# Edge passes of a graph layer: three buffers of gathered rows, node rows in one transfer and two groups ahead

**Trace summary.** How to read it: one execution, slowest core, us unless ns; L and a number is a source line. 1 busy time by engine, 2 the same in 40 slices (tenths; PEclk the granted TensorE clock), 3 DMA queues, 4 the chain that set the end, 5 groups by cost and what they waited for, 6 DMA issues and landing times. The chain is left out here.

```text
span 2237.4 us, 51667 instructions
## 1 busy us (share of the span) xinstructions
PE 1942.1 (87%) x9037; PEld 1183.2 (53%) x9038; DVE 1575.1 (70%) x2630; ACT 1360.4 (61%) x4830; POOL 1180.6 (53%) x1200
## 2 busy tenths in 40 slices
PE   5889999999999998298899999999999944399996
PEld 2346555555555555144565555555555523366664
DVE  7668888888888878365888888888888847522221
ACT  1228887878788888222588888788888852121111
POOL 3246565665565655143656556555655524145554
PEclk9999999999999999599999999999999965599998
DMA  5668888888888887555888888888888857423332
GB/s 173 169 200 249 248 258 249 249 252 251 248 259 241 260 250 237 168 186 172 256 240 256 251 258 253 246 259 253 252 253 257 254 160 248 158 49 51 54 51 35
DMA packets 344473, 470.57 MB, mean 210 GB/s; under 512 B 66555, under 2 KB 279011, under 8 KB 344422
## 3 DMA queue, kind: packets, MB, share of 16 engines
q0 software_dynamic: 85632, 231.07, 38.0%
q1 hardware_dynamic: 257950, 238.12, 33.9%
q10 hardware_dynamic: 840, 0.83, 0.1%
HBM read 393.57 MB, written 94.38 MB: 218 GB/s over the span
## 5 line engine op out<-in xcount | busy, mean ns | idle before, releaser
L859 POOL DMA_INDIRECT e_work<-kv_table,e_si x880 | 897.9, 1020 | 605.4 <-PE e_ps_s L905 306.6
L878 PE MATMUL e_ps_e<-e_we,e_ft 112*128 112x256 f32 x3520 | 885.6, 395 | 67.4 <-DMA e_ft<-in_ft 38.8
L958 ACT ACTIVATE e_work<-e_work 128x64 f32<-128x64 f32 x3520 | 888.4, 335 | 11.3
L878 PEld LDWEIGHTS e_ps_e<-e_we,e_ft 112*128 112x128 f32 x3520 | 638.4, 191 | 290.1 <-issue 149.5
L1015 DVE TENSOR_TENSOR e_work<-e_work,e_ps_e 128x1024 f32<-128x1024 f32 x440 | 534.3, 1214 | 47.5 <-DMA e_work<-kv_table,e_si 46.4
L1026 DVE TENSOR_TENSOR e_prod<-e_work,e_ps_q 128x512 f32<-128x512 f32 x440 | 298.3, 678 | 96.9 <-issue 95.1
L890 PE MATMUL e_ps_q<-q,e_hotT 64*128 x880 | 308.0, 430 | 15.0 <-issue 12.4
L976 ACT COPY e_q_odd<-q 64x256 f32 x440 | 176.8, 402 | 221.2 <-issue 190.1
L905 PE MATMUL e_ps_s<-e_work,e_seg 128*64 128x264 f32 x1760 | 300.7, 421 | 11.7 <-issue 11.7
L893 PE MATMUL e_ps_q<-e_q_odd,e_hotT 64*128 64x256 f32 x880 | 308.2, 430 | 0.0
L1033 DVE TENSOR_REDUCE e_lg<-e_prod 128x8 f32<-128x512 f32 x440 | 299.7, 681 | 3.0
(11 more groups left out here) (260 smaller groups left out, 1436.1 us busy)
## 6 DMA issues: line engine op xcount, KB each, us to landing
e_ft<-in_ft SPq DMA_DIRECT2D x880, 112.0 KB
partials<-e_res SPq DMA_DIRECT2D x440, 132.0 KB
e_drow<-local_dst SPq DMA_DIRECT2D x176, 80.0 KB
e_work<-kv_table,e_si POOLq DMA_INDIRECT x880, 4.3
kv_table<-first_outs SPq DMA_DIRECT2D x25, 256.0 KB
kv_table<-middle_outs SPq DMA_DIRECT2D x25, 256.0 KB
w<-in_w1x SPq DMA_DIRECT2D x8, 512.0 KB, 9.9
w<-in_w2x SPq DMA_DIRECT2D x8, 512.0 KB, 9.5
```

Of the source, the lines that this page charges most:

```text
L859: nc.gpsimd.indirect_dma_start(work[:, par, i, p, KAT:SLOT], None, tables["kv"], bass.IndirectOffsetOnAxis(si[:, par, g:g + 1], 0), bounds ...
L878: mm = nc.tensor.matmul(ps_e[:, pair_slot(par, p), i], ft[:, par, i, p, c], we[:, c], start=(c == 0), stop=(c == 1))
L958: mul = nc.scalar.activation(row[:, h * HW:h * HW + C], row[:, VAT + h * C:VAT + (h + 1) * C], ACT.Copy, scale=row[:, h * HW + C:(h + 1) * ...
```

**Timings so far.**

| | us |
|---|---|
| time, median of 3 (2237.57 to 2241.49) | 2239.84 |
| the profiled execution, its own time | 2239.11 |
| its span | 2237.4 |
| TensorE busy | 1942.1 (87%) |
| VectorE busy | 1575.1 (70%) |
| ScalarE busy | 1360.4 (61%) |
| GpSimd busy | 1180.6 (53%) |
| TensorE idle ahead of `L878`, until features had landed | 38.8 |
| VectorE idle ahead of `L1015`, until gathered rows had landed | 46.4 |
| VectorE idle ahead of `L1072`, until node rows had landed | 88.6 |
| GpSimd idle ahead of `L859`, until TensorE's sums | 306.6 |

**Computes.**

```python
q, k, v = x @ Wq + bq, x @ Wk + bk, x @ Wv + bv          # per node, 4 heads of 64
e  = edge_attr @ We                                      # per edge, from 194 numbers
kj = k[src] + e
vj = v[src] + e
logits = einsum('ehc,ehc->eh', q[dst], kj) / sqrt(64)
ex  = exp(logits - segment_max(logits, dst)[dst])
a   = ex / segment_sum(ex, dst)[dst]
agg = segment_sum(vj * a, dst)                           # back to nodes
```

**Patch.**

`work` and `si` get three buffers (`RING = 3`), so a gather waits for the sums of three groups before instead of two. The node rows of a group come in one transfer over all 128 partitions, of 1,280 contiguous bytes each, instead of two over 64 partitions, and are issued two groups ahead, as the indices are. Features stay one group ahead. As pairs of buffers for the rest and threes for `work` meet only every six groups, the loop body holds six groups in place of two, and runs six times. The tile reads and the order of index, rows, features and stores on SyncE stay. The first three groups, not two, gather all their slots. Every engine's stage function gets `ring` and `third` as further arguments; those hunks only put `ring` for `par` and are left out here.

```diff
@@ -30,6 +30,7 @@
 LAST_NODE = NW * WIN - 1
 S = T + NW - 1
 G = 10
+RING = 3
 PAIRS = G // 2
 HALVES = S // G
 SC, SR = PAIRS, 2 * HALVES
@@ -174,10 +175,11 @@
         sem = semaphores(self.nc, self.ctx, nm + "load_")
         self.we = sb("we", [EDR, 2, D])
         self.ft = sb("ft", [EDR, 2, 2, PAIRS, 2, P])
-        self.si = sb("si", [P, 2, G], U32)
+        self.si = sb("si", [P, RING, G], U32)
         self.drow = sb("drow", [P, 2, PAIRS, P], BF16)
         self.s_w = sem("weights")
-        self.s_index, self.s_dr = ([sem(f"{n}{i}") for i in range(2)] for n in ("index", "drow"))
+        self.s_index = [sem(f"index{i}") for i in range(RING)]
+        self.s_dr = [sem(f"drow{i}") for i in range(2)]
         self.s_ft = [[sem(f"features{i}_{p}") for p in range(PAIRS)] for i in range(2)]
         return self
 
@@ -186,6 +188,9 @@
 
     def column(self, u, i, p):
         return u * G + i * PAIRS + p
+
+    def columns(self, u):
+        return slice(u * G, (u + 1) * G) if isinstance(u, int) else ds(u * G, G)
 
     def tile_of(self, sp, u, i, p):
         col = self.column(u, i, p)
@@ -193,15 +198,12 @@
         return sp.value_load(self.k["slots"][0:1, 0, col], min_val=0, max_val=T - 1)
 
     def rows_of_nodes(self, sp, u, par):
-        for i in range(2):
-            lo = self.column(u, i, 0)
-            rows = self.tables["local"][lo:lo + PAIRS] if isinstance(u, int) else self.tables["local"][ds(lo, PAIRS)]
-            sp.dma_start(self.drow[i * WIN:(i + 1) * WIN, par], rows[None].to_broadcast([WIN, PAIRS, P])
-                         ).then_inc(self.s_dr[par], 16)
-
-    def index(self, sp, u, par):
-        col = slice(u * G, (u + 1) * G) if isinstance(u, int) else ds(u * G, G)
-        sp.dma_start(self.si[:, par], self.k["src_col"][:, col]).then_inc(self.s_index[par], 16)
+        rows = self.tables["local"][self.columns(u)].rearrange("(i q) e -> i (q e)", i=2)
+        sp.dma_start(self.drow[:, par].rearrange("p q e -> p (q e)"),
+                     rows[:, None].to_broadcast([2, WIN, PAIRS * P])).then_inc(self.s_dr[par], 16)
+
+    def index(self, sp, u, ring):
+        sp.dma_start(self.si[:, ring], self.k["src_col"][:, self.columns(u)]).then_inc(self.s_index[ring], 16)
 
     def features(self, sp, u, par, p):
         for i in range(2):
@@ -256,7 +258,7 @@
                              "sources"))
         s_rows = [sem(f"rows{i}") for i in range(2)]
         CUT = 11
-        FIRST_SKIP = 2 * G // SC
+        FIRST_SKIP = RING * G // SC
 
         def at(j):
             return slice(j, j + 1) if isinstance(j, int) else ds(j, 1)
@@ -758,7 +760,7 @@
         s_w, s_index, s_dr, s_ft = loads.s_w, loads.s_index, loads.s_dr, loads.s_ft
         hotT = sb("hotT", [P, 2, PAIRS, P])
         q_odd = sb("q_odd", [P, PAIRS, D])
-        work = sb("work", [P, 2, 2, PAIRS, SLOT])
+        work = sb("work", [P, RING, 2, PAIRS, SLOT])
         prod = sb("prod", [P, 2, 2, D])
         lg, mT = sb("lg", [P, 2, H, G]), sb("mT", [4 * G, 2, P])
         diff = sb("diff", [P, H, G])
@@ -768,20 +770,25 @@
             sem(n) for n in ("e", "q", "eInSbuf", "prod", "logits", "turned", "scan", "maxT", "diff",
                              "expw", "seg", "hotT", "weighted", "sums", "res", "maxBack", "maxcol"))
         s_tpassed, s_ppassed, s_apassed, s_odd = sem("tpassed"), sem("ppassed"), sem("apassed"), sem("oddQueries")
-        s_g = [[sem(f"gathered{i}_{p}") for p in range(PAIRS)] for i in range(2)]
+        s_g = [[sem(f"gathered{i}_{p}") for p in range(PAIRS)] for i in range(RING)]
         s_st = [sem(f"stored{i}") for i in range(2)]
         block = ctx.enter_context(nc.Block())
 
         def stages(eng, stage):
 
-            stage(0, 0, 0, True, False)
-            stage(1, 1, 0, True, True)
-            stage(2, 0, 1, True, True)
-            with eng.Fori(1, HALVES // 2 - 1) as i:
-                stage(i * 2 + 1, 1, i, True, True)
-                stage(i * 2 + 2, 0, i + 1, True, True)
-            stage(HALVES - 1, 1, HALVES // 2 - 1, True, True)
-            stage(HALVES, 0, HALVES // 2, False, True)
+
+            LOOPS = (HALVES - RING) // (2 * RING)
+            for u in range(RING):
+                stage(u, u % 2, u // 2, u % RING, u // RING, True, u > 0)
+            with eng.Fori(0, LOOPS) as it:
+                for u in range(RING, 3 * RING):
+                    stage(it * (2 * RING) + u, u % 2, it * RING + u // 2, u % RING, it * 2 + u // RING, True, True)
+            for u in range(RING + 2 * RING * LOOPS, HALVES):
+                stage(u, u % 2, u // 2, u % RING, u // RING, True, True)
+            stage(HALVES, HALVES % 2, HALVES // 2, HALVES % RING, HALVES // RING, False, True)
+
+        def behind(ring, n):
+            return (ring - n) % RING
 
         def is_last(u):
             return isinstance(u, int) and u == HALVES - 1
@@ -819,12 +826,20 @@
                 rows = tables["part"][lo:lo + P] if isinstance(u, int) else tables["part"][ds(lo, P)]
                 sp.dma_start(rows, res[:, par, p]).then_inc(s_st[par], 16)
 
-            def stage(u, par, half2, has_a, has_c):
+            def stage(u, par, half2, ring, third, has_a, has_c):
                 if has_c:
 
                     sp.wait_ge(s_ee, u * PAIRS)
+                if isinstance(u, int) and u == 0:
+                    loads.index(sp, 1, 1)
+                    loads.rows_of_nodes(sp, 1, 1)
+                if not isinstance(u, int) or u + 2 < HALVES:
+                    loads.index(sp, u + 2, behind(ring, 1))
+                    sp.wait_ge(s_hotT, u + 1)
+                    loads.rows_of_nodes(sp, u + 2, par)
                 if has_a and not is_last(u):
-                    load_next(u, par)
+                    for p in range(PAIRS):
+                        loads.features(sp, u + 1, 1 - par, p)
                 if has_c and not early(u, 2):
                     for p in range(PAIRS - 2, PAIRS):
                         store(u - 2, par, p)
@@ -832,12 +847,6 @@
                     for p in range(PAIRS - 2):
                         store(u - 1, 1 - par, p)
 
-            def load_next(u, par):
-                loads.index(sp, u + 1, 1 - par)
-                loads.rows_of_nodes(sp, u + 1, 1 - par)
-                for p in range(PAIRS):
-                    loads.features(sp, u + 1, 1 - par, p)
-
             stages(sp, stage)
             for p in range(PAIRS - 2, PAIRS):
                 store(HALVES - 1, 1, p)
@@ -846,20 +855,20 @@
 
         @block.gpsimd
         def _(pool):
-            def stage(u, par, half2, has_a, has_c):
+            def stage(u, par, half2, ring, third, has_a, has_c):
                 if not has_a:
                     return
-                wait_alone(pool, s_index[par], half2 * 16 + 16, s_ppassed)
+                wait_alone(pool, s_index[ring], third * 16 + 16, s_ppassed)
                 for p in range(PAIRS):
-                    if not early(u, 2):
-
-                        wait_alone(pool, s_sum, u * PAIRS + (p + 1 - 2 * PAIRS), s_ppassed)
+                    if not early(u, RING):
+
+                        wait_alone(pool, s_sum, u * PAIRS + (p + 1 - RING * PAIRS), s_ppassed)
                     for i in range(2):
                         g = i * PAIRS + p
-                        nc.gpsimd.indirect_dma_start(work[:, par, i, p, KAT:SLOT], None, tables["kv"],
-                                                     bass.IndirectOffsetOnAxis(si[:, par, g:g + 1], 0),
+                        nc.gpsimd.indirect_dma_start(work[:, ring, i, p, KAT:SLOT], None, tables["kv"],
+                                                     bass.IndirectOffsetOnAxis(si[:, ring, g:g + 1], 0),
                                                      bounds_check=NP - 1, oob_is_err=False
-                                                     ).then_inc(s_g[par][p], 16)
+                                                     ).then_inc(s_g[ring][p], 16)
 
             stages(pool, stage)
 
@@ -1007,23 +1016,23 @@
 
         @block.vector
         def _(v):
-            def join(u, par, half2, p):
-
-                v.wait_ge(s_g[par][p], half2 * 32 + 32)
+            def join(u, par, ring, third, p):
+
+                v.wait_ge(s_g[ring][p], third * 32 + 32)
                 v.wait_ge(s_e, u * PAIRS + (p + 1))
-                rows = work[:, par, :, p, KAT:SLOT].rearrange("p t (o d) -> p t o d", o=2)
+                rows = work[:, ring, :, p, KAT:SLOT].rearrange("p t (o d) -> p t o d", o=2)
                 nc.vector.tensor_tensor(
                     rows, rows, ps_e[:, pair_slot(par, p), :, None, :].to_broadcast([P, 2, 2, D]), ALU.add
                 ).then_inc(s_ee, 1)
 
-
...
             def turned_hot(u, par, use):
 
-                v.wait_ge(s_dr[par], use * 32)
+                v.wait_ge(s_dr[par], use * 16)
                 nc.vector.tensor_scalar(hotT[:, par], drow[:, par], k["own_n"][:, 0:1], None, ALU.is_equal
                                         ).then_inc(s_hotT, 1)
```

(42 more changed lines are left out.)

**Predicted.** SyncE's issuing of transfers was taken to bound the edge passes at about 17.2 us a group; 0.67 us less on 86 groups is 58 us, so 2239.8 - 58 = 2182 us, range 2148 to 2218 us.

**Outcome.** Run time went up by 3.9%.

The changed kernel takes 2323.01 us, median of 4 runs (2322.60 to 2338.61), against 2238.7 us before on the same chip: a ratio of 1.039, 95% interval 1.035 to 1.044. It is about 84 us slower. Its profiled execution took 2322.96 us, with a span of 2321.2 us.

The account below looks back on a forecast made before the run.

Parts of the forecast that it names:

- What sets the pace: Edge-pass loops: SyncE, issuing the transfers, sets a group's period at 17.12 us without a wait; TensorE close behind at 16.3 us.
- The gain in the sum: SyncE in the edge passes: one of two row issues removed, 0.67 us on 86 groups, 58 us in all.
- The fall to 16.6 us a group: SyncE's group period in the edge passes falls to about 16.6 us, with TensorE's 16.3 us the next bound.
- One transfer instead of two as pure gain: Node-row load on SyncE: one of two row issues, 0.6 to 0.7 us, is removed; no cost of the single transfer entered.
- The price of the longer loop body: Six-group bodies make queues fetch more; 1.0 us more a group on SyncE would end at about 2268 us; slower: 0.07.
- The third buffer: Frees GpSimd's gathers, but joins waited only 5.3 us in 300 us for gathered data: little by itself.

**Why the prediction was wrong.**

**The main cause.** The change made the kernel 84 us slower (2323.0 us against 2238.7 us, ratio 1.039) for two reasons of about equal size. First, its loop body holds six groups of edges instead of two, and the code of such a body is loaded again on every pass through the loop: at each of the five turns in an edge pass (the jumps back to the start of the body) SyncE and ScalarE stand while code is loaded, 4.40 and 4.46 us at the turn read closely. The kernel before with only its loop body made six groups long took 2276.5 us against 2235.4 us, ratio 1.019. Second, the node rows in one transfer over 128 partitions instead of two over 64: with this transfer put back into two, all else as changed, the kernel took 2285.9 us, and the ratio fell from 1.039 to 1.021. In the kernel before, with only the node rows loaded two groups ahead, one transfer gave a ratio of 1.021 and two gave 1.002.

**What sets the pace: borne out for the kernel before.** The forecast took SyncE, with no wait in its 17.12 us a group, to set the period. In the kernel before with its node rows loaded two groups ahead, still in two transfers, VectorE no longer waits for node rows (88.6 us before), yet SyncE's groups stay at 17.12 and 17.32 us in the first edge pass and the ratio is 1.002. That a stand of 4.4 us on SyncE shows almost whole in the edge passes, with 3.6 to 4.6 us a turn, agrees with it. But SyncE starts a group only when the joins of the group before are done. So data that land late lengthen its period as well: with the node rows in one transfer its groups took 17.4 us in the mean of the first pass, against 17.2 us.

**The gain in the sum, 0.67 us less a group for one row issue less: mis-sized, the first step that failed.** It took about the length of one issue as the gain, and even that too long: the two together last 1.16 us, so one is 0.58 us. The wide issue takes 0.65 us, and more time passes behind it. From the start of the index load to the first feature transfer it is 506.14 - 503.48 = 2.66 us in the changed kernel and 507.52 - 504.75 = 2.77 us before. That saves 0.11 us a group, 9 us on 86 groups, not 58 us. The fall to 16.6 us a group never came: in the changed kernel the groups beside the turns take 17.5 us in the mean. A right size here would still have forecast a faster kernel; the way of the change comes from the next two steps.

**One transfer instead of two as pure gain: the second step that failed, a cost put at nothing.** The forecast counted issues and not how the transfer engines share the packets. The 128 packets of 1,280 bytes are the same in both forms, 55 ns each. In the kernel before, with the rows in one transfer two groups ahead, it took 5.2 us from the start of the first packet to that of the last, against 2.1 us in two transfers. At most 3 or 4 of the packets were under way at once, against at most 6 to 19 with two transfers. Feature packets of 1,024 bytes took 65.0 ns instead of 52.7 ns in the mean, and the joins' wait for gathered rows went from 46.4 us to 196.8 us. That the packets share fewer engines is what these numbers mean together; the trace doesn't name the engine of a packet, and a single transfer over all engines was not tried. In the changed kernel, with three buffers, the joins hardly wait, and the same transfer shows instead as 24 us more busy time of TensorE and 10 us more waiting for features. The Trainium skill, "DMA: Bandwidth & Descriptors", section "Why a DMA increments its semaphore by 16 and not by 1", says that a transfer is shared by the largest number of engines, at most 16, that divides the outermost dimensions of both its sides. By that rule the single transfer, whose source has 2 as its outermost dimension, runs on 2 engines, and one with 64 on 16. The few packets under way and their stretched start agree with it.

**The price of the longer loop body: seen, left out of the sum, the third step that failed.** The forecast named it as the strongest way to slower, at 1.0 us a group spread over all groups, with a net end at 2268 us, and gave a slower kernel a chance of 0.07. In the kernel before with only its body made six groups long the price is not spread. Groups between turns keep their length, and a turn's group takes 20.4 to 22.3 us instead of 17.2 us; the whole cost 41 us. Four us in six groups are 0.67 us a group, which alone would have eaten the forecast gain. A sign of it lay open in the trace before: 35 packets of code loading in the whole execution, none between 400 and 700 us, which means that the loop of two groups ran from held code. With the body of six there are 182. The Trainium skill, "Runtime: NRT & Kernel Launch", section "Instruction fetch mechanics", says that a taken branch to a target outside the code held at the time stalls the engine until it is fetched; the gap of 4.40 us at the turn, with SyncE and ScalarE standing at once, agrees.

**The slower TensorE was not foreseen.** In the stretch of the changed kernel read closely, TensorE idled behind a turn and again before late features, and the granted clock fell after it: to 0.88 and 0.78 in two windows of 5 us behind the turn, and to 0.50 in one about 50 us later, after a wait of 1.9 us for features. In two windows of 160 us it was 0.95 and 0.96, against 0.99 before. The same 9037 matmuls took 1980.8 us instead of 1942.1 us. The longer body alone does little of this, with 1946.6 us; all of the change but the single transfer gives 1957.0 us.

**The third buffer: borne out, though it was never run alone.** The forecast gave it little, because joins waited only 5.3 us in 300 us for gathered rows. With all of the change but the single transfer the ratio is 1.021, with the longer body alone 1.019 and with the earlier rows alone 1.002, which leaves nothing for the buffer. GpSimd's wait for TensorE grew from 306.6 to 503.9 us in the changed kernel, and the joins hardly waited for its gathers.

**What stays open.** With twelve groups in the body the changed kernel turns twice in a pass instead of five times, and took 2322.3 us, no less. VectorE stood at its turns as well (13.7 us in all), which explains a part. The cost of a turn is thus shown for the kernels with the old transfers only. How turns, the stretched row transfer and the clock act on each other is not settled.

**What to carry to other kernels.**

Before a rotation of buffers lengthens a loop body, look whether the loop runs from held code (no packets of the code queue inside it), and price the turn: here about 4 us for each, and a body of four groups lost more than one of six. Merging two transfers saves only the difference of the issues as measured between their neighbours; look at the outermost dimension of both sides before merging, since the packets may start over 5.2 us instead of 2.1 us. A wait taken off an engine that doesn't set the pace can be worth nothing: here it was 88.6 us of VectorE's.

**What the runs showed of the hardware.**

- A loop of 166 (SyncE) and 174 (ScalarE) instructions ran without loading code; one of 330 and 345 loaded it again on every pass, in packets of 8,192 bytes (ScalarE's instructions that only wait are not counted). Each turn of the longer loops cost 3.6 to 4.6 us.
- More code in the body with fewer turns was cheaper with the old transfers (six groups 1.019, four groups 1.038), and of no use with the single row transfer (twelve groups 1.038, six groups 1.039).
- Two row transfers of 64 partitions and one of 128 move the same 128 packets of 55 ns, and differ by a factor of 2.5 in the time over which these start (2.1 and 5.2 us). At most 3 or 4 of the packets of the one transfer were under way at once.
- Idle time of TensorE of 1.5 to 2 us, behind a turn or before late features, was followed by a lower granted clock, 0.78 and 0.50 in windows of 5 us.
